# Turning exponentials with 96 stationary columns, and unread products ahead of the last group's scores

### Which function is being tuned?

```python
scores = jnp.einsum('bqhe,bkhe->bhqk', q, k) / math.sqrt(D_HEAD)
scores = jnp.where(causal[None, None], scores, -jnp.inf)
pattern = jax.nn.softmax(scores, axis=-1)
...
z = jnp.einsum('bhqk,bkhe->bqhe', pattern, v)
...
att = jax.nn.softmax(jnp.einsum('bhqd,bhkd->bhqk', q, k) * hd ** (-0.5), axis=-1)
o = jnp.einsum('bhqk,bhkd->bhqd', att, v).transpose(0, 2, 1, 3).reshape(B, S, D)
```

### What does the change do?

Each turn of exponentials now reads all 96 columns of `score` and writes 96 rows of `t_bank`; the three columns more are set to zero once by GpSimd. From step `LAST` = 168 on, where the last group begins, each unit's scores are preceded by products of 320 columns that go to columns 192 to 511 of `s_pair`, which nothing reads: two for a unit of the first attention, four for one of the second. They stand behind the wait for the exponentials.

```diff
+LAST = ROUND * (NG - 1)
...
+            pool.memset(score[:, :, :, S:SL], 0.0).then_inc(s["score_pad"], 1)
...
-            def scores(unit):
+            def scores(t, unit):
...
                 at_least(pe, s["exp_done"], k)
+                if t >= LAST:
+                    for _ in range(1 if kind == "a" else 2):
+                        for r in range(2):
+                            pe.matmul(s_pair[0:SL, r, 2 * SL:512], wq_hi[:, 0, 0:SL].bitcast(F32R), wk_hi[:, 0, 0:512 - 2 * SL].bitcast(F32R), start=True, stop=True)
...
                     k = ORDER[unit]
+                    if k == 0:
+                        pe.wait_ge(s["score_pad"], 1)
                     pe.wait_ge(s["exp_done"], k + 1)
                     at_least(pe, s["et_out"], k)
                     for at in range(UH):
-                        ins = pe.transpose(t_bank[0:S, at * SL:(at + 1) * SL], score[:, k % 2, at, 0:S], ident[0:SL, 0:SL])
+                        ins = pe.transpose(t_bank[0:SL, at * SL:(at + 1) * SL], score[:, k % 2, at, :], ident[0:SL, 0:SL])
...
-                    scores(unit)
+                    scores(t, unit)
```

More of the change, by code:

```diff
@@ L326, in program @@
             h_loaded0 h_loaded1 h_loaded2 res_ready n1pb_ready
-            fill_done fill_free0 fill_free1 fill_free2 fill_free3 score_done max_ready exp_done et_done et_out pv_done zinv_done z_out
+            fill_done fill_free0 fill_free1 fill_free2 fill_free3 score_pad score_done max_ready exp_done et_done et_out pv_done zinv_done z_out
             r_ready r_stored0 r_stored1 route gap_ready ex_ready  pos_ready rows_copied scattered0 scattered1 counts_done tables
```

### What did one profiled run look like?

How to read it: one execution, slowest core, us unless ns; L and a number is a source line. 1 busy time by engine, 2 the same in 40 slices (tenths; PEclk the granted TensorE clock), 3 DMA queues, 4 the chain that set the end, 5 groups by cost and what they waited for, 6 DMA issues and landing times.

```text
span 1290.8 us, 26831 instructions
## 1 busy us (share of the span) xinstructions
PE 1136.8 (88%) x9157; PEld 1047.0 (81%) x9157; DVE 652.6 (51%) x1877; ACT 552.3 (43%) x1675; POOL 362.6 (28%) x448
## 2 busy tenths in 40 slices
PE   1777999999999999999999999998816899999990
PEld 1655989999899899898999988887616899999990
DVE  4187445454654655655555553333332355555554
ACT  0333245556565465555555554353302233333330
POOL 5460221131351252432342251132340112112120
PEclk9878899999999899999899986576556899999996
DMA  8402000000000000000000000000037511111138
GB/s 184 103 22 60 14 1 2 10 2 11 10 20 10 10 20 10 11 19 10 5 17 11 6 22 3 6 15 10 14 89 184 150 38 43 40 40 40 40 88 242
DMA packets 62970, 52.64 MB, mean 41 GB/s; under 512 B 29071, under 2 KB 57220, under 8 KB 62869
## 3 DMA queue, kind: packets, MB, share of 16 engines
q1 hardware_dynamic: 42003, 35.90, 10.9%
q0 software_dynamic: 11024, 12.83, 3.7%
q10 hardware_dynamic: 9842, 2.57, 1.1%
HBM read 32.69 MB, written 18.48 MB: 40 GB/s over the span
## 4 chain that ended last, share of the span: by engine, by line
PE 72%; DVE 8%; DMA 7%; issue 6%; ACT 2%; POOL 2%; ACTq 1%; DVEq 1%; SPq 0%; POOLq 0%
PE bank L1377 12%; PE s_pair L1558 9%; PE bank L1452 9%; PE bank L1435 7%; PE bank L1570 7%; PE bank L1488 5%; PE bank L1499 4%; PE s_pair L1421 4%; PE s_pair L1425 3%; DMA y_d<-y_row,xt 2%; PE s_pair L1415 2%; PE bank L1503 2%; POOL xs_d L778 2%; PE bank L1483 1%; DVE txt_h L1016 1%
## 5 line engine op out<-in xcount | busy, mean ns | idle before, releaser
L886 ACT ACTIVATE score<-s_pair,nmax 96x93 f32<-96x93 f32 x768 | 195.1, 338 | 51.5 <-DVE nmax L1157 51.5
L709 POOL TENSOR_TENSOR ln_rstd<-ln_var,neg_half 96x1 f32<-96x1 f32 (+2 forms) x72 | 49.0, 680 | 574.5 <-DVE ln_var L1204 399.5
L879 ACT COPY eT<-bank 93x384 f32<-93x384 f32 x192 | 91.3, 475 | 229.4 <-PE bank L1435 229.2
L1452 PE MATMUL bank<-v,eT 93*96 93x65 f32 (+1 forms) x1536 | 169.2, 250 | 1.5 <-DVE z L1182 1.0
L1157 DVE TENSOR_REDUCE nmax<-s_pair 96x4 f32<-96x372 f32 x192 | 103.3, 538 | 126.4 <-PE s_pair L1425 78.8
L1452 PEld LDWEIGHTS bank<-v,eT 93*96 93x96 f32 x1536 | 160.8, 179 | 4.1 <-issue 2.3
L1558 PE MATMUL s_pair<-xT,w_now 96*128 96x128 f32 (+1 forms) x1296 | 159.3, 280 | 3.2 <-DVE w_now L463 1.8
L1558 PEld LDWEIGHTS s_pair<-xT,w_now 96*128 96x128 f32 (+1 forms) x1296 | 157.3, 197 | 4.0 <-DVE xT L1267 4.0
L1435 PE MATMUL bank<-ident,score 96*93 96x96 f32 x768 | 117.7, 280 | 6.3 <-ACT score L886 6.3
L787 POOL DMA_INDIRECT y_d<-y_row,xt x54 | 51.7, 957 | 250.2 <-DVE y_row L1290 250.2
L937 ACT ACTIVATE hidT<-s_pair 128x384 f32<-128x384 f32 x108 | 52.7, 490 | 151.7 <-PE s_pair L1558 151.6
(11 more groups left out here) (243 smaller groups left out, 2153.9 us busy)
## 6 DMA issues: line engine op xcount, KB each, us to landing
experts_w<-in_L_ffn_w SPq DMA_DIRECT2D x16, 576.0 KB
xt<-xs_d SPq DMA_DIRECT2D x54, 97.0 KB, 1.9
r_d<-r_out SPq DMA_DIRECT2D x8, 279.0 KB
txt_d<-txt_h SPq DMA_DIRECT2D x22, 84.0 KB, 1.7
h_in<-txt_d SPq DMA_DIRECT2D x8, 231.0 KB
last_r<-r_d SPq DMA_DIRECT2D x3, 576.0 KB, 6.8
last_ya<-y_d SPq DMA_DIRECT2D x3, 576.0 KB, 8.4
last_yb<-y_d SPq DMA_DIRECT2D x3, 576.0 KB, 7.0
```

What stands on the lines that cost most here:

```text
L879: act.copy(eT[0:S, k % 2, :], t_bank[0:S, 0:UH * SL]).then_inc(s["et_out"], 1)
L886: ins = act.activation(score[:, k % 2, at, 0:S], s_pair[0:SL, at // 2, at % 2 * SL:at % 2 * SL + S], ACT.Exp, bias=nmax[:, k % 2, at:at + 1])
L1452: ins = pe.matmul(z_bank[0:SL, h * w:(h + 1) * w], eT[0:S, k % 2, at * SL:(at + 1) * SL], v, start=True, stop=True)
```

### How long did it take before?

| what | us |
| --- | --- |
| time, median of 3 (lowest, highest) | 1298.9 (1285.8, 1321.9) |
| the profiled execution's own time | 1292.6 |
| its span | 1290.8 |
| TensorE busy with products, whole span | 1136.8 |
| VectorE busy | 652.6 |
| ScalarE busy | 552.3 |
| 768 turns of exponentials (L1435), TensorE busy | 117.7 |
| 768 exponentials (L886), ScalarE busy | 195.1 |

### Faster or slower?

Change in run time: +1.3%.

| | before | changed | ratio, 95% interval |
| --- | --- | --- | --- |
| median, 20 runs each | 1301.2 us | 1315.0 us | 1.0128 [1.0094, 1.0162] |
| lowest, highest | 1283.7, 1327.2 | 1299.9, 1327.1 | |
| the profiled execution's own time | 1292.6 us | 1314.9 us | |
| its span | 1290.8 us | 1313.0 us | |

The changed kernel is slower by 1.3%, where 44 us less, 3.4%, was forecast.

The account below looks back on a forecast made before the run. TensorE was taken to bound the attention stage, at full clock until about 760 us and half clock in the last group. Turns 24 plus products 20 made 44 us off 1292.6, so about 1250 us, between 1222 and 1280.

Parts of the forecast that it names:

- the products' own price: Last group, between exponentials and next scores: 108 added products at about 0.15 us each cost 16 us at full clock.
- What the clock would give back: Last group: products raise the clock, six steps take 20.5 us instead of 27.0; 20 us gained, own cost off.
- What the wider turns would save: 168 units before the last group: turns at 96 columns cost about 0.085 us, not 0.125; 24 us saved.
- The bad case that was named: Idle time in each step keeps the clock at half; products cost 32 us, eating the turns' 24; about 1303 us.

### Why was the prediction wrong?

**The main cause.** In the last group of sequences 108 unread products of 320 columns were added. They cost some 15 us of TensorE's time at full clock, and the clock gave back at most about as much, not the 36 us that were counted on. In the part from the last group's first step to the last turn of exponentials, length times granted clock is 120 us with them in two traces of the changed kernel, 106 in the trace of before and 105 with the wider turns alone. Beside the kernel before on one chip, the changed kernel had 9.1 us more of span times clock, the turns' saving already taken off, and the same time at half clock, 283.7 against 285.3 us; its time was 0.7% longer there and 1.3% in the first comparison. With every run of that chip taken it was 11 us of work more and 21 us less at half clock, which gives 10 back. What was forecast as the products' own price, 16 us, was right.

**What the clock would give back.** The prediction held that with the products in, the last group would run at nearly full clock, and counted 20 us of gain for this with their own cost off. This step failed, and it was the larger error: 36 us were to come back from the clock (the 20 and the products' own 16), and between 1 and 10 did. Four sequences of the last group were to take 82 us instead of 108 and took 113; at full clock they would have taken 80 (113.2 us at 0.71), so the work was forecast rightly and the clock wrongly. The profiled last part ran at a mean clock of 0.69, in a second trace at 0.64, at 0.64 before and at 0.63 with the wider turns and no products. One trace with the products and the old turns reached 0.77. The clock answers to the products, but not in proportion: half as many left the time at half clock no shorter, and only twice as many cut it from 297.5 to 215.6 us. That gave 41 us back for 34 us of work, and the kernel was at 0.9951 of before, [0.9888, 1.0013], so no gain that is clear of the noise either. The prediction reasoned from "half clock when projections are missing" to "full clock when some work stands in for them". TensorE had not been idle in that group: its products were busy 155 of 166 us before the change. In the changed kernel the waits for exponentials were still there:

```profile
PE s_pair L1418 <- ACT score L888: 5.4, 8, 0.9
PE bank L1443 <- ACT score L888: 3.0, 4, 1.6
```

(us in total, times, longest; from the last group's first step to the last turn), 8.4 us together, where the kernel before had these:

```profile
PE bank L1435 <- ACT score L886: 4.4, 5, 1.3
PE s_pair L1415 <- ACT score L886: 3.3, 6, 1.1
PE s_pair L1425 <- ACT score L886: 2.5, 4, 0.9
```

10.2 us. The pauses hardly change, since the products come behind the same wait. Whether these pauses keep the clock down is not shown, either way. With the same products issued before the turns instead, the clock of the last part was again 0.69, and the kernel took 1.0170 of before, [1.0087, 1.0254], in the two runs that this ratio has; but TensorE's waits for exponentials were 13.1 us there, so the pauses had not been taken away. In none of the eight traces were they: TensorE stood idle for 9 to 14 us of the last part in each, at clocks from 0.60 to 0.77.

**What the wider turns would save.** The prediction read 0.125 us for a turn with 93 stationary columns against 0.083 for one of z with 128, laid the whole difference on the odd 93 and counted 24 us. This step failed too, by some 20 us. In the chain four turns went from 0.50 to 0.47 us, which over 168 units is 168 x 0.03 = 5 us; the turns alone took 0.9976 of before, [0.9916, 1.0036], with 3 us less of span times clock. The loads did become shorter, the median of one from 161 to 126 ns. First before, then the changed kernel, all 768 (shortest, median, longest in ns):

```profile
L1435 PEld LDWEIGHTS bank<-ident,score x768: 157/161/283, 158.3 to 926.5; 96*93 96x93 f32 x192
```

```profile
L1443 PEld LDWEIGHTS bank<-ident,score x768: 122/126/290, 162.7 to 948.8; 96*96 96x96 f32 x192
```

But most of it had been hidden. The trace of before had shown this already. Its chain of waits has a place where the same turns, with 93 columns, stand between projections and not between scores and products with v:

```profile
161.45 1.11 PE bank L1377 x6
162.56 0.33 PE bank L1435 x4
162.89 1.08 PE bank L1377 x6
```

0.33 us for four, 0.083 each, what the turns of z cost. With 96 columns the same place takes the same time, here in the trace of the kernel with the wider turns alone:

```profile
158.29 1.11 PE bank L1379 x6
159.41 0.33 PE bank L1439 x4
159.74 1.08 PE bank L1379 x6
```

So of the 0.17 us more in steady state 0.03 belong to the width, and the rest comes with what stands around the turns. Why scores ahead of them make them dearer, the traces do not say. Setting this one place beside the steady state would have taken some 20 us out of the sum.

**The bad case that was named.** "The clock stays at half, the products cost 32 us and eat the 24 of the turns, 1303 us" had one half of what came true: the clock did not come up. Its price was wrong, since the products cost 15 us and not 32: where the time at half clock stays as it is, added work costs what it costs at full clock. The turns' 24 us were wrong too, by some 20. The two errors nearly cancel, so that its 1303 us lie not far from the measured 1306.7 and 1315.0 us by luck. By its own numbers it also gives 1292.6 + 32 - 24 = 1301 us and not 1303.

**The clock ahead of the last group.** The changed kernel's trace had 58.0 us at half clock between its first turn and the last group, before's had 23.9. It is no effect of the change. A second trace of the same changed kernel had 20.5 us there and took 596.2 us for the part instead of 612.4; a kernel with only the products, the same as before up to the last group, had 88.7 us and took 632.3. Less half the time at half clock the part is 590 and 588 us with turns of 93 columns, and 583 to 587 us with 96, in six traces. The 10.5 us that the profiled changed run lost there are chance, and they hid a gain of some 4 us by the turns. The Trainium skill, TensorE: Matmul & The Clock Gate, section "What's actually happening", says that the gate's observation is free-running and not tied to the start of a kernel, so that where a transition falls varies from run to run. That it varies the traces show, with identical code 16 us apart; that this is the reason no run here shows.

**What stays open.** Which pauses bring the clock down and what work would hold it up was not settled, and no kernel without the pauses was run. Nor was it settled why half the products came with 20 us more at half clock than the kernel before, how much the clock gave back for the 108 products within 1 to 10 us, and why the first comparison has 1.3% and the second 0.7%: the changed kernel's work is the same in both, 1161.5 and 1162.6 us, its time at half clock 293.8 and 283.7 us, and the clock of the runs of before in the first is not on record.

### What carries over to other kernels?

Work added to hold a clock up is paid for certainly and at once, while here the clock's answer was neither certain nor proportional; price the work from the rows, and forecast no return before one run with it, and one with twice as much, has shown the granted clock. Where a kernel's time swings with the clock, compare span times mean clock, and the time at half clock, over all runs: here the first told 9 us apart while single spans of one kernel swung by over 40. And before a difference in duration is put down to a shape, look for the same instruction among other neighbours.

### What did the runs show of the hardware that I had not expected?

Between the first turns and the last group TensorE pauses for 0.4 to 0.7 us at waits for exponentials, once or twice in four of the groups, some seven steps into the group. The pauses stand at the same steps in all eight traces, and most falls of the clock in this part came 0.9 to 3.5 us behind the start of one, but not every pause brought a fall: in the trace of before the pauses at 330.6, 334.2, 517.8 and 521.4 us passed without one, the ones at 422.9 and 608.5 us brought 10.2 us each at half clock. Nor had every fall such a pause: a stretch of 3.4 us at half clock began at 412.6 us, where TensorE had not paused. With the products alone, where the code up to there is that of the kernel before, all four places brought a fall, of 20.4 to 23.9 us. The Trainium skill, TensorE: Matmul & The Clock Gate, section "HAM oscillation — how this bites in real kernels", explains repeated falls by a wait for a transfer in each turn of a loop that outlasts the gate's observation. TensorE waited for no transfer in these stretches, and the longest of its waits from step 167 on was 1.3 us before the change. The same page's section "A second HAM failure mode: psum-queue depth-cycling" tells of another kernel, whose clock went up and down with frequent short pauses between groups of products; that is nearer to what these traces show, though no run here took the pauses away.

A load of 96 columns took a median of 126 ns and one of 93 columns 161 ns, in the same place among the same neighbours, and the chain felt 8 ns of it (0.50 and 0.47 us for four). Between projections four turns took 0.33 us with either width, behind scores 0.47 to 0.50 us.
